# A two-layer transformer block on eight cores: one VectorE maximum over two PSUM banks instead of two, and where it stands in the queue

## Chip, cores and metric

The kernel runs on 8 cores of one Trainium2 chip. Every core takes one of the eight batch rows (256 tokens of width 256) through the whole network; nothing is exchanged between cores. The metric is the device time in microseconds of the slowest core.

## Reference

Four residual blocks follow each other: layer-0 cross attention with fp8-rounded inputs, a mixture-of-experts FFN, layer-1 cross attention with int8 rounding, and an adapter FFN. The change lies in the first. It has 16 heads of 128 columns in 8 groups, and each head has two softmaxes: its "own" one over the 256 tokens of the row and its "cross" one over 64 context rows.

```python
q  = _ln(linear(ln_out, wq));   k  = _ln(linear(ln_out, wk));   v = linear(ln_out, wv)
qx = _ln(linear(ln_out, wqx));  kx, vx = split(cond @ w_kv_x.T); kx = _ln(kx)
def _gqa(q, k, v):
    scores = jnp.einsum('bsghd,btgd->bghst', q, k) * scale
    p = jax.nn.softmax(scores, axis=-1)
    return jnp.einsum('bghst,btgd->bsghd', p, v)
core = _gqa(q, k, v)            # own:   256 x 256 per head
xout = _gqa(qx, kx, vx)         # cross: 256 x  64 per head
return quantised(concat(core, xout) / proj_smooth) @ wproj.T
```

## The kernel before

Each engine runs its own instruction queue in the order in which the code is written, and engines wait for each other by semaphores. The attention of layer 0 goes head by head. A head's 256 token rows are two row tiles of 128 (t = 0 and 1). The scores of tile t stand in one PSUM bank: 256 own columns and next to them 64 cross columns. There is one such pair of banks (`ps_s`), so the scores of a head overwrite those of the head before it, tile by tile, once ScalarE has read them.

What happens to head i, in the names of the code:

- TensorE, `scores(i)`: for each tile an own and a cross product (lines 797 and 798); the second raises `scores_done`.
- VectorE, `tops(i)`: for each tile a wait for `scores_done`, then the negated maximum of the 256 own columns (line 603) and of the 64 cross columns (line 604); the second raises `top_ready`.
- ScalarE, `exponentials(i)`: for each tile a wait for `top_ready`, then the exponentials of the own (line 359) and the cross columns (line 361), each with its row sum, which the profile lists as a second small instruction. The second raises `exp_ready`.
- VectorE, `probabilities(i)`: for each tile a wait for `exp_ready`, the reciprocals of the sums (line 611) and two multiplications (lines 613 and 614).
- TensorE transposes the probabilities (lines 811, 812), ScalarE copies them out (`probabilities_out`, lines 367 and 370), TensorE multiplies them with the values (`values_weighted`, lines 824 and 825), ScalarE scales the result (`over_smooth`, line 378), VectorE rounds it to fp8 (`output_rounded`, lines 476 and 478), and TensorE projects it (line 834).

A loop over steps n orders the queues. In step n TensorE does the scores of head n+1, the value products of head n−1, the transposes of head n and the projection of head n−3. VectorE does the maxima of head n+1, the rounding of head n−2, then the probabilities of head n+1. ScalarE does the exponentials of head n+1, the scaling of head n−1, then the copies of head n. Every second step also makes the queries of a later group: TensorE lines 702 and 783, ScalarE lines 345 and 351, VectorE lines 499, 503, 587 and 595, GpSimd lines 226 and 243. In many steps VectorE has work of later layers behind it as well (lines 1323 to 1349 and 1604).

Of the kernel before, what the change touches and what calls it, by code (L numbers as in the profile page):

```python
# [11 lines left out]
ALU = mybir.AluOpType  # L12
ACT = mybir.ActivationFunctionType
AX = mybir.AxisListType
# [3 lines left out]
B, S, SC, D, HD = 1, 256, 64, 256, 128  # L18
G, NH = 8, 16
KT = D // 128  # L20
TT = S // 128
# [51 lines left out]
def attention_layer0(nc, sem, sb, early_sb, ps, P, work, w_q, xs_parts, x, ctxT, x1, x1_ready, ident, minus_half,  # L73
# [47 lines left out]
    top = sb("top", [128, 2, TT, 2])  # L121
# [30 lines left out]
    ps_q, ps_s = ps[:, 0:2], ps[:, 2:4]  # L152
# [274 lines left out]
    def vector(dve, beside):  # L427
# [170 lines left out]

        def tops(i):
            s = i % 2  # L600
            for t in range(TT):
                dve.wait_ge(scores_done, TT * i + t + 1)
                nc.vector.tensor_reduce(top[:, s, t, 0:1], ps_s[:, t, 0:S], AX.X, ALU.max, negate=True)  # L603
                nc.vector.tensor_reduce(top[:, s, t, 1:2], ps_s[:, t, S:S + SC], AX.X, ALU.max, negate=True  # L604
                                        ).then_inc(top_ready, 1)

        def probabilities(i):
            s = i % 2
# [51 lines left out]
        for n in STEPS:  # L660
            if head(scored(n)):
                tops(scored(n))
            if (g := group_at(n, 4)) is not None and g != 1:
                query_variances()
            if n == -2:
                probabilities(0)
                query_statistics(1)
                query_variances()
                keys_out(1)
            if n == -1:  # L670
                query_shifts(1)
                queries_normalised(1)
            if head(n - 2):
                output_rounded(n - 2)
            if (g := group_at(n, 5)) is not None:
                query_statistics(g)

            if n >= 0 and head(scored(n)):
                probabilities(scored(n))
            if (g := group_at(n, 4)) is not None and g != 1:  # L680
                query_shifts(g)
                queries_normalised(g)
            beside(n)
# [1382 lines left out]
```

## Time and profile before

| | us |
|---|---|
| median of 3 runs | 186.67 (186.61 to 186.70) |
| the profiled execution | 186.71 |
| its span on the slowest core (core 2) | 185.0 |
| spans of the eight cores | 184.1 to 185.0 |
| the 16 heads' maxima | start 37.6, end 114.3 of the span |
| busy: PE, VectorE, ScalarE, GpSimd | 165.4, 139.7, 113.5, 52.4 |

The span runs from the first to the last instruction; the 1.7 us between it and the time lie outside of it. In the rows, PE is TensorE, DVE is VectorE, ACT is ScalarE and POOL is GpSimd; `a_top` are the maxima, `a_p` and `a_px` the own and cross exponentials, `a_total` the row sums, `ps` is PSUM.

### The profile page before, as it was taken

Reading aid. Unit: us, or ns where it says so; the run is one execution under the profiler, and the core shown is the slowest. Engines: PE = TensorE matmul, PEld = TensorE weight load, DVE = VectorE, ACT = ScalarE, POOL = GpSimd, SP = SyncE. Lnnn points to the kernel's source line nnn. Section 1 sums busy time; section 2 is a strip of 40 time slices with the busy share of each in tenths; the row PEclk is TensorE's granted clock in tenths of the full one; section 3 lists DMA queues with packets and bytes.
Section 4 is the critical chain, followed back from the end, with each engine's and each line's share of the span. In section 5 each row is a group of like instructions: output and inputs, shape, how many; then the busy total and the mean of one; then the engine's idle time right before and its main releaser. Section 6 shows DMA issues by size and latency. Waiting matters only on the chain.

```text
span 185.0 us, 3555 instructions; the slowest of 8 cores (184.1 to 185.0 us)
## 1 busy us (share of the span) xinstructions
PE 165.4 (89%) x1108; PEld 144.3 (78%) x1108; DVE 139.7 (76%) x524; ACT 113.5 (61%) x350; POOL 52.4 (28%) x87
## 2 busy tenths in 40 slices
PE   4999966897999999998998989798999999888870
PEld 4999644666999999997997978697999987586660
DVE  2647784786697997999999979586897948578461
ACT  3076418177789998779997999653554654442310
POOL 5900720527383444160707100001040202000500
PEclk9999999999999999999999999999999999999997
DMA  4799999989799911930000000000000000000001
GB/s 99 217 324 314 329 270 181 156 213 300 268 331 289 187 29 60 303 153 0 0 2 4 0 0 2 4 0 0 2 4 0 0 4 2 0 0 0 4 2 57
DMA packets 6343, 18.99 MB, mean 103 GB/s; under 512 B 1772, under 2 KB 3380, under 8 KB 5812
## 3 DMA queue, kind: packets, MB, share of 16 engines
q0 software_dynamic: 2016, 10.75, 22.6%
q1 hardware_dynamic: 4308, 8.01, 14.8%
q8 instruction: 9, 0.15, 0.3%
q14 instruction: 10, 0.08, 0.2%
HBM read 20.59 MB, written 0.26 MB: 113 GB/s over the span
## 4 chain that ended last, share of the span: by engine, by line
PE 55%; DVE 21%; ACT 14%; issue 6%; POOL 2%; DVEq 0%; ACTq 0%; POOLq 0%
PE ps L58 9%; PE ps L1738 7%; PE ps L702 7%; PE ps L1753 4%; ACT a_p L359 4%; PE ps L797 3%; PE ps L824 3%; ACT a_px L361 3%; PE ps L783 2%; PE ps L1789 2%; DVE a_top L603 2%; DVE work L595 2%; PE ps L811 2%; DVE a_q_stats L499 2%; PE ps L834 1%
## 5 line engine op out<-in xcount | busy, mean ns | idle before, releaser
L58 PE MATMUL ps<-ident 128*128 128x128 f32 x164 | 23.0, 301 | 2.6 <-POOL ident L251 2.6
L58 PEld LDWEIGHTS ps<-ident 128*128 128x128 f32 x164 | 22.2, 217 | 3.1 <-POOL ident L251 2.6
L226 POOL TENSOR_TENSOR a_q_rstd<-a_q_var,minus_half 128x8 f32<-128x8 f32 x8 | 13.4, 1681 | 32.5 <-DVE a_q_var L503 32.5
L359 ACT ACTIVATE a_p<-ps,a_top 128x256 f32<-128x256 f32 x32 | 15.2, 474 | 10.6 <-DVE a_top L604 10.5
L797 PE MATMUL ps<-work 128*128 128x256 f32 x64 | 20.0, 394 | 0.0
L824 PE MATMUL ps<-a_pT,work 128*128 128x256 f32 x64 | 17.5, 396 | 1.7 <-ACT a_pxT L370 1.7
L1130 POOL TENSOR_TENSOR late_rstd<-late_mv,minus_half 128x1 f32<-128x1 f32 x6 | 3.5, 586 | 53.1 <-DVE late_mv L1391 53.1
L1738 PE MATMUL ps<-w_q,xs_parts 128*128 128x256 f32 x100 | 17.0, 295 | 0.3 <-issue 0.3
L702 PE MATMUL ps<-w_q,xs_parts 128*128 128x256 f32 x128 | 17.2, 287 | 0.0
L702 PEld LDWEIGHTS ps<-w_q,xs_parts 128*128 128x128 f32 x128 | 15.9, 191 | 0.1
L603 DVE TENSOR_REDUCE a_top<-ps 128x1 f32<-128x256 f32 x32 | 13.4, 419 | 3.1 <-PE ps L798 2.3
L243 POOL TENSOR_SCALAR work<-work,a_q_rstd,a_q_shift 128x128 f32<-128x128 f32 x28 | 14.6, 533 | 3.0 <-DVE a_q_shift L587 3.0
L1738 PEld LDWEIGHTS ps<-w_q,xs_parts 128*128 128x128 f32 x100 | 13.6, 189 | 1.3 <-issue 0.4
L378 ACT ACTIVATE a_y<-ps,a_inv_smooth 128x256 bf16<-128x256 f32 x32 | 13.6, 490 | 0.8 <-PE ps L825 0.8
L824 PEld LDWEIGHTS ps<-a_pT,work 128*128 128x128 f32 x64 | 10.9, 190 | 3.3 <-ACT a_pxT L370 2.4
L798 PEld LDWEIGHTS ps<-a_kxT,work 128*128 128x128 f32 x64 | 12.1, 190 | 1.7
L613 DVE TENSOR_SCALAR a_p<-a_p,a_total 128x256 f32<-128x256 f32 x32 | 11.3, 354 | 1.1
L702 PE MATMUL ps<-a_w_kv,xs_parts 128*128 128x512 f32 x32 | 8.9, 411 | 3.6 <-ACT work L324 1.8
L1205 ACT ACTIVATE late_th<-ps,late_half 128x128 f32<-128x128 f32 x18 | 6.6, 368 | 7.3 <-PE ps L1738 5.4
L351 ACT ACTIVATE work<-ps,a_q_affine 128x512 f32<-128x512 f32 x14 | 10.1, 773 | 1.3 <-PE ps L783 1.2
L1753 PE MATMUL ps<-late_down,late_hT 128*128 128x256 f32 x36 | 10.7, 384 | 0.0
L702 PEld LDWEIGHTS ps<-a_w_kv,xs_parts 128*128 128x128 f32 x32 | 5.6, 188 | 6.5 <-issue 5.6
(238 smaller groups left out, 410.9 us busy)
## 6 DMA issues: line engine op xcount, KB each, us to landing
w_q<-in_w_q POOLq DMA_DIRECT2D x8, 512.0 KB, 10.4
late_up<-in_up SPq DMA_DIRECT2D x1, 2304.0 KB, 12.3
w_q<-in_up POOLq DMA_DIRECT2D x1, 2304.0 KB, 12.1
a_w_kv<-in_w_kv POOLq DMA_DIRECT2D x4, 512.0 KB, 15.1
a_w_kvx<-in_w_kvx SPq DMA_DIRECT2D x4, 512.0 KB, 13.9
a_w_out<-in_w_out POOLq DMA_DIRECT2D x1, 2048.0 KB, 30.9
late_down<-in_down SPq DMA_DIRECT2D x1, 1152.0 KB, 15.8
late_w_kv<-in_a_wkv SPq DMA_DIRECT2D x1, 512.0 KB, 13.7
```

Of the source, the lines that this page charges most:

```text
L58: nc.tensor.matmul(bank[:, 0:128], ident[:], ident[:], start=True, stop=True)
L226: nc.gpsimd.tensor_tensor(out, var, minus_half[0:rows, 0:columns], ALU.pow).then_inc(ready, 1)
L243: last = nc.gpsimd.tensor_scalar(q_norm[:, 0, cols], q_raw[:, g % 2, 0, cols], q_rstd[:, 0, j:j + 1], q_shift[:, j:j + 1], ALU.mult, ALU.add)
L359: nc.scalar.activation(p[:, s, t], ps_s[:, t, 0:S], ACT.Exp, bias=top[:, s, t, 0:1], accum_out=total[:, s, t, 0:1])
L378: last = nc.scalar.activation(y[:, i % 2, part * S:(part + 1) * S], ps_o[i][:, part, :], ACT.Copy, scale=inv_smooth[:, c:c + 1])
L603: nc.vector.tensor_reduce(top[:, s, t, 0:1], ps_s[:, t, 0:S], AX.X, ALU.max, negate=True)
L702: last = nc.tensor.matmul(out, part[:, kind, kt, rows], w[:, kt], start=kt + n == 0, stop=kt + n == KT)
L797: nc.tensor.matmul(ps_s[:, t, 0:S], qT[:, g % 2, 0, rows], kT[:, g, :], start=True, stop=True)
L798: nc.tensor.matmul(ps_s[:, t, S:S + SC], qT[:, g % 2, 1, rows], kxT[:, g % HALF_G, g // HALF_G], start=True, stop=True).then_inc(scores_do ...
L824: nc.tensor.matmul(ps_o[i][:, 0, :], v[:, k, cols], pT[:, s, k, :], start=k == 0, stop=k == TT - 1)
L1738: last = nc.tensor.matmul(ps[:, up_bank(u), 0:2 * HID], rows_part[:, t, kt], up_part[:, kt], start=kt + n == 0, stop=kt + n == KT + len(pa ...
L1753: nc.tensor.matmul(ps[:, SUM_BANKS[t], 0:D], hT[:, s], down[:, e], start=u % NE == 0, stop=u % NE == NE - 1).then_inc(down_done, 1)
```

## The change

The cross maxima of both tiles of a head are taken by one instruction, which reads 64 columns in each of the two banks and writes two numbers per partition. It stands between the two own maxima, and has the wait for the second tile's scores ahead of it. The semaphore `top_ready`, which counts tiles, rises behind this instruction and again behind the second own maximum.

```diff
         def tops(i):
             s = i % 2
-            for t in range(TT):
-                dve.wait_ge(scores_done, TT * i + t + 1)
-                nc.vector.tensor_reduce(top[:, s, t, 0:1], ps_s[:, t, 0:S], AX.X, ALU.max, negate=True)
-                nc.vector.tensor_reduce(top[:, s, t, 1:2], ps_s[:, t, S:S + SC], AX.X, ALU.max, negate=True
-                                        ).then_inc(top_ready, 1)
+            dve.wait_ge(scores_done, TT * i + 1)
+            nc.vector.tensor_reduce(top[:, s, 0, 0:1], ps_s[:, 0, 0:S], AX.X, ALU.max, negate=True)
+            dve.wait_ge(scores_done, TT * i + 2)
+            nc.vector.tensor_reduce(top[:, s, :, 1], ps_s[:, :, S:S + SC], AX.X, ALU.max, negate=True
+                                    ).then_inc(top_ready, 1)
+            nc.vector.tensor_reduce(top[:, s, 1, 0:1], ps_s[:, 1, 0:S], AX.X, ALU.max, negate=True
+                                    ).then_inc(top_ready, 1)
```

On VectorE's queue, the maxima of the last head (15) stand like this before, between a piece of later-layer work and the rounding of an earlier head:

```order
L1604 TENSOR_TENSOR w_q<-late_up,w_q 128x512
L603 TENSOR_REDUCE a_top<-ps 128x1 [waits a0_scores_done]
L604 TENSOR_REDUCE a_top<-ps 128x1
L603 TENSOR_REDUCE a_top<-ps 128x1 [waits a0_scores_done]
L604 TENSOR_REDUCE a_top<-ps 128x1
L476 TENSOR_SCALAR a_clipped<-a_y 128x512 [waits a0_out_done,a0_y_ready]
```

The same place of the changed kernel, where lines below the edit are numbered two higher:

```order
L1606 TENSOR_TENSOR w_q<-late_up,w_q 128x512
L602 TENSOR_REDUCE a_top<-ps 128x1 [waits a0_scores_done]
L604 TENSOR_REDUCE a_top<-ps 128x2 [waits a0_scores_done]
L606 TENSOR_REDUCE a_top<-ps 128x1
L476 TENSOR_SCALAR a_clipped<-a_y 128x512 [waits a0_out_done,a0_y_ready]
```

Four instructions became three, and the second wait for TensorE stands one instruction earlier: ahead of the instruction that lets ScalarE begin with the first tile. The other engines' queues are the same, and so is VectorE's apart from these 16 places. On ScalarE, what waits for the maxima is, in both kernels:

```order
L359 ACTIVATE a_p,a_total<-ps,a_top 128x256 [waits a0_top_ready,a0_pT_done]
L361 ACTIVATE a_px,a_total<-ps,a_top 128x64
L359 ACTIVATE a_p,a_total<-ps,a_top 128x256 [waits a0_top_ready]
L361 ACTIVATE a_px,a_total<-ps,a_top 128x64
L378 ACTIVATE a_y<-ps,a_inv_smooth 128x256 [waits a0_cat_ready,a0_pv_done]
```

Nothing moved here; the first wait is for the first count of a head, the second for its second.

## Rows read from the trace of the kernel before

**Rows 1.** The page: span, and busy time by engine.

```profile
span 185.0 us, 3555 instructions; the slowest of 8 cores (184.1 to 185.0 us)
PE 165.4 (89%) x1108; PEld 144.3 (78%) x1108; DVE 139.7 (76%) x524; ACT 113.5 (61%) x350; POOL 52.4 (28%) x87
```

**Rows 2.** The waits: waiter, released by, us in total, times, longest.

```profile
ACT a_p L359 <- DVE a_top L604: 10.5, 10, 4.0
```

**Rows 3.** Lines 603, 604: ns min/median/max. Timeline: another reduction (start, us).

```profile
L603 DVE TENSOR_REDUCE a_top<-ps x32: 408/418/426, 37.6 to 113.7; 128x1 f32<-128x256 f32 x32
L604 DVE TENSOR_REDUCE a_top<-ps x32: 208/215/218, 38.0 to 114.1; 128x1 f32<-128x64 f32 x32
...
75.09 0.68 DVE L1323 TENSOR_REDUCE late_w_amax<-late_w_raw 128x2 f32<-128x512 f32 x1
```

**Rows 4.** Timeline, head 12: start us, duration us, engine, line, [idle before <-releaser].

```profile
101.35 0.41 DVE L603 TENSOR_REDUCE a_top<-ps 128x1 f32<-128x256 f32 x1
...
101.68 0.21 DVE L604 TENSOR_REDUCE a_top<-ps 128x1 f32<-128x64 f32 x1
101.81 0.41 DVE L603 TENSOR_REDUCE a_top<-ps 128x1 f32<-128x256 f32 x1
101.99 0.47 ACT L359 ACTIVATE a_p<-ps,a_top 128x256 f32<-128x256 f32 x1 [1.38 <-DVE a_top L604]
...
102.27 0.31 DVE L476 TENSOR_SCALAR a_clipped<-a_y 128x512 f16<-128x512 bf16 x1
...
103.38 0.21 ACT L361 ACTIVATION_READ_ACCUMULATOR a_px<-ps,a_top 128x1 f32 x1
...
103.63 0.17 DVE L611 RECIPROCAL a_total<-a_total 128x2 f32<-128x2 f32 x1
```

**Rows 5.** The chain that ended last: head 8, then head 12 (start, us, what).

```profile
82.99 0.33 DVE a_top L603
83.32 0.13 DVE a_top L604
83.45 0.21 DVE a_clipped L476
...
101.76 0.14 DVE a_top L604
```

**Rows 6.** Timeline, heads 1 and 2.

```profile
48.66 0.47 ACT L359 ACTIVATE a_p<-ps,a_top 128x256 f32<-128x256 f32 x1 [0.18 <-DVE a_top L604]
...
48.73 0.42 DVE L603 TENSOR_REDUCE a_top<-ps 128x1 f32<-128x256 f32 x1
...
50.31 0.17 DVE L611 RECIPROCAL a_total<-a_total 128x2 f32<-128x2 f32 x1
...
51.18 0.16 DVE L587 SCALAR_TENSOR_TENSOR a_q_shift<-a_q_stats,a_q_rstd 128x4 f32<-128x4 f32 x1 [0.16 <-POOL a_q_rstd L226]
...
52.93 0.47 ACT L359 ACTIVATE a_p<-ps,a_top 128x256 f32<-128x256 f32 x1 [0.64 <-DVE a_top L604]
...
55.61 0.56 ACT L370 ACTIVATE a_pxT<-ps 64x128 f32<-64x128 f32 x2
...
56.28 1.08 PE L824 MATMUL ps<-a_pT,work 128*128 128x256 f32 x4
```

**Rows 7.** Timeline, head 6: the second tile's own maximum.

```profile
71.52 0.42 DVE L603 TENSOR_REDUCE a_top<-ps 128x1 f32<-128x256 f32 x1
```

**Rows 8.** Timeline, head 15, and TensorE's first work behind it.

```profile
113.35 0.33 PE L798 MATMUL ps<-a_kxT,work 128*128 128x64 f32 x2
113.40 0.21 DVE L604 TENSOR_REDUCE a_top<-ps 128x1 f32<-128x64 f32 x1
...
113.71 0.47 ACT L359 ACTIVATE a_p<-ps,a_top 128x256 f32<-128x256 f32 x1 [0.36 <-DVE a_top L604]
113.72 0.42 DVE L603 TENSOR_REDUCE a_top<-ps 128x1 f32<-128x256 f32 x1
...
117.01 0.66 PE L811 MATMUL ps<-ident,a_p 128*128 128x128 f32 x4 [0.99 <-ACT a_pxT L370]
```

## The prediction

> **What bounds the kernel now.** I read the page first: over a span of 185.0 us TensorE is busy for 165.4, VectorE for 139.7, ScalarE for 113.5 [rows 1]. In the stretch of the 16 heads (37.6 to 117 us) no engine bounds alone, so I went to the waits. ScalarE waits for the maxima ten times, 10.5 us in all, at the start of the own exponentials (line 359), and the releaser is the cross maximum, line 604 [rows 2]. By the timeline these are heads 0, 1, 2, 6, 7, 8, 10, 12, 14 and 15. So the moment that matters in a head is mostly not when VectorE has finished its four maxima, but when it has finished the first two.
>
> The chain that ended last says the same. From 47 to 71 us it runs along TensorE. From 71.5 to 117 us it goes back and forth between VectorE and ScalarE. For heads 7, 9, 10, 12 and 14 it crosses from the first tile's cross maximum to ScalarE, as at 101.76 [rows 5]. In heads 11 and 13 ScalarE's queue is the later one, whatever the maxima do. Only in head 8 does it run through all four maxima into VectorE's next work (82.99 to 83.45) [rows 5].
>
> Head 12 shows one lap [rows 4]: own maximum at 101.35, cross at 101.68, and ScalarE, idle for 1.38 us, starts at 101.99. Its last row sum ends at 103.59, and 0.04 us later VectorE takes the reciprocals (103.63). The second tile's maxima and the rounding (line 476, 102.27) lie beside ScalarE's work. A saving there is given back as waiting at line 611.
>
> **The new instruction.** 256 columns take 418 ns and 64 take 215 [rows 3]: 203 ns for 192 columns, 1.06 ns each, and 147 ns fixed. A queue moves on earlier: the next operation starts 0.33 us behind the own maximum's start and 0.13 behind the cross one's [rows 4], so the fixed part that holds the queue is 0.06 us. The changed operation reads 2 x 64 columns; nothing here reduces two rows out of two PSUM banks. The nearest row is line 1323, which makes two results per partition out of 512 columns in 0.68 us [rows 3]; 147 + 512 x 1.06 gives 0.69, so a second row costs nothing of its own there. I take 147 + 128 x 1.06 = 283 ns, and 0.20 us of the queue. Bounds: 215 ns, the present cross maximum, from below, and 430, two of them, from above.
>
> Four maxima took 0.92 us of the queue (101.35 to 102.27) [rows 4]; three take 0.33 + 0.20 + 0.33 = 0.86. VectorE saves 0.06 us a head, 1.0 in 16.
>
> [...]
>
> **What the change costs, by kind of passage.**
>
> 1. Both tiles' scores are there and the path goes to ScalarE: it starts behind 128 cross columns instead of 64, 283 − 215 = **+0.07 us**.
> 2. The path stays on VectorE through all maxima: **−0.06 us**.
> 3. VectorE waits for the second tile's scores. Before, the wait stood behind the first tile's cross maximum; now it stands ahead of what releases ScalarE. Head 15 has it [rows 8]: the first cross maximum starts at 113.40, the second tile's product (from 113.35) ends at 113.68, and the second own maximum starts at 113.72 rather than at 113.53. The new operation takes the start at 113.72, 0.32 us behind the old cross maximum's, and ends 0.07 later than that: ScalarE gets **+0.39 us**. VectorE's next work starts 0.20 + 0.33 behind the wait instead of 0.33 + 0.13: **+0.07 us**.
>
> **Head by head.** Queued behind the waiting instruction is the rest of VectorE's head; who waits is said with each.
>
> - Head 0: passage 1, ScalarE had been idle. +0.07; the next key transposes, and TensorE, start that much later.
> - Heads 1 to 5: TensorE leads, passage 3 stands in heads 1 and 3 to 5. Most of it disappears beside TensorE, not all. At head 1 ScalarE is released at 48.66, before the second own maximum at 48.73 [rows 6]; it gets 0.07 + 0.39 = 0.46 later. VectorE's reciprocals at 50.31 follow at once, and push the query work at 51.18, which had waited for GpSimd and leaves VectorE some 0.2 us ahead of it: about 0.24 late. So are the maxima of head 2; with passage 1 ScalarE starts at 52.93 + 0.31. From there it has no gap until its copies at 55.61, which end at 56.17, and TensorE starts at 56.28 [rows 6]. Of the 0.11 between I give the release 0.06 (from ScalarE to VectorE it took 0.04 in the lap above). Room for 0.05: TensorE is 0.26 late. ScalarE's further delay of head 4 (0.1) I take to find room before the next copies that TensorE waits for.
> - Head 6: passage 3 at 71.52 [rows 7], where the path goes on along VectorE: +0.07.
> - Heads 7, 9, 10 and 12: passage 1, four times +0.07 = 0.28. Head 8: −0.06. Heads 11 and 13: 0.
> - Heads 14 and 15: head 14's 0.07 delays VectorE, but head 15's second scores come from TensorE, released by ScalarE's copies of head 13. So they don't add: +0.39 for both. ScalarE has no gap after that until TensorE, idle for 0.99 us, starts at 117.01 [rows 8]. Behind it TensorE's queue is full and all of it moves.
>
> Sum: 0.26 + 0.07 + 0.28 − 0.06 + 0.39 = **+0.94 us**. The profiled execution took 186.71, its span 185.0 with 1.7 around it; the median is 186.67. So 187.65 against the one, **187.6** against the other, slower by 0.5%. What can be told from no change is 0.2%, 0.37 us (186.30 to 187.04).
>
> **Rivals.**
>
> *It costs little.* With the new operation at the lower bound, passage 1 is free, head 1's delay is 0.1 smaller and leaves 0.03 at TensorE, and head 8 gives at most 0.1 before ScalarE's queue is the later one. Head 15 keeps 0.32. Together about +0.25: **186.9**, not to be told from no change. For it: nothing in the rows has this shape. Against it: the three durations of rows 3 lie on one line over the columns, so 64 more should cost 0.07. Chance 0.17.
>
> *VectorE's saving decides.* If the path runs through all the maxima, as in head 8, every one of the ten heads from 6 to 15 gives 0.06: 0.6 us, **186.1**. This needs the VectorE passage in more than half of them, since a passage to ScalarE costs as much as one on VectorE saves, and head 15's wait not to show. For it: VectorE has work directly behind the maxima in every head, and releasers are inferred from semaphores. Against it: ScalarE was idle in front of the maxima in seven of these ten heads. Chance 0.11. [...]
>
> *Two banks are read like two operations.* At 430 ns passage 1 costs 0.215, head 8 loses 0.09, and head 1's and head 2's delays grow by 0.15 each: and head 15 0.15: some 1.5 more, **189.1**. Chance 0.07.
>
> My forecast has 0.65. Slower by over 0.2%: 0.65 + 0.07 = 0.72; within: 0.17; faster: 0.11. The range goes from 186.7, inside the first rival, to 188.5, for an operation between my price and the upper bound; faster (0.11) and two full operations (0.07) stay out.
>
> **What the profile after should show.** The new line at 283 ns (215 or 430 speak for the first and the third rival); VectorE's maxima in 0.86 us where scores are early; ScalarE's start 0.38 behind the new operation's start. At head 1 the operation starts where the second own maximum did, ScalarE 0.4 later. At head 15 VectorE waits for line 798 in front of the two-bank operation, and ScalarE starts about 0.9 later than 113.71, which the end of the span repeats. The TensorE copies wait at 56.28 should be new, of about 0.2 us. I am wrong if the shift at 113.71 is under 0.4, which would mean that ScalarE or VectorE had room on the way which the chain does not show, or if it is there and gone by the end.

## The result, and the profile after

The changed kernel took 187.47 us in the median (187.45 to 187.67, 5 runs) against 186.61 (186.38 to 186.70, 5 runs) of the kernel before on the same chip: 1.005 times, 95% interval 1.0035 to 1.0065, or +0.86 us. The forecast was 187.6, slower by 0.94. Five executions of the runs reported here took over 200 us, with some cores at a granted clock of 0.81 to 0.93 where the others show 0.99; medians and ratios leave them out.

The page of the changed kernel. Its slowest core is now core 1; the spans run from 184.4 to 185.8 us, against 184.1 to 185.0 [rows 1].

```profile
span 185.8 us, 3539 instructions; the slowest of 8 cores (184.4 to 185.8 us)
PE 165.6 (89%) x1108; PEld 144.3 (78%) x1108; DVE 139.0 (75%) x508; ACT 113.5 (61%) x350; POOL 52.4 (28%) x87
```

VectorE has 16 instructions and 0.7 us of work less, and the kernel is slower. The waits and the new line show where (waiter, releaser, us in total, times, longest; then ns min/median/max):

```profile
ACT a_p L359 <- DVE a_top L604: 11.5, 10, 4.1
```
```profile
L604 DVE TENSOR_REDUCE a_top<-ps x16: 275/283/292, 37.8 to 114.1; 128x2 f32<-128x128 f32 x16
its engine sat idle before it (us, times) until:
  PE ps L800: 1.3, 6
```

ScalarE waits ten times as before, but 11.5 us instead of 10.5 [rows 2]. The two-bank maximum takes 283 ns, and in front of it VectorE waits six times for TensorE, 1.3 us in all: heads 1, 3 to 6 and 15. The timeline has these lines for heads 1, 6, 12 and 15 (start us, us):

```profile
48.65 0.29 DVE L604 TENSOR_REDUCE a_top<-ps 128x2 f32<-128x128 f32 x1 [0.23 <-PE ps L800]
48.86 0.41 DVE L606 TENSOR_REDUCE a_top<-ps 128x1 f32<-128x256 f32 x1
48.98 0.47 ACT L359 ACTIVATE a_p<-ps,a_top 128x256 f32<-128x256 f32 x1 [0.57 <-DVE a_top L604]
...
71.64 0.29 DVE L604 TENSOR_REDUCE a_top<-ps 128x2 f32<-128x128 f32 x1 [0.23 <-PE ps L800]
71.85 0.41 DVE L606 TENSOR_REDUCE a_top<-ps 128x1 f32<-128x256 f32 x1
72.03 0.47 ACT L359 ACTIVATE a_p<-ps,a_top 128x256 f32<-128x256 f32 x1 [1.02 <-DVE a_top L604]
...
101.63 0.41 DVE L602 TENSOR_REDUCE a_top<-ps 128x1 f32<-128x256 f32 x1
101.97 0.28 DVE L604 TENSOR_REDUCE a_top<-ps 128x2 f32<-128x128 f32 x1
102.16 0.41 DVE L606 TENSOR_REDUCE a_top<-ps 128x1 f32<-128x256 f32 x1
102.33 0.47 ACT L359 ACTIVATE a_p<-ps,a_top 128x256 f32<-128x256 f32 x1 [1.46 <-DVE a_top L604]
102.50 0.38 DVE L476 TENSOR_SCALAR a_clipped<-a_y 128x512 f16<-128x512 bf16 x1
...
113.41 0.43 DVE L602 TENSOR_REDUCE a_top<-ps 128x1 f32<-128x256 f32 x1
...
113.69 0.33 PE L800 MATMUL ps<-a_kxT,work 128*128 128x64 f32 x2
114.06 0.29 DVE L604 TENSOR_REDUCE a_top<-ps 128x2 f32<-128x128 f32 x1 [0.23 <-PE ps L800]
...
114.45 0.47 ACT L359 ACTIVATE a_p<-ps,a_top 128x256 f32<-128x256 f32 x1 [0.69 <-DVE a_top L604]
...
117.74 0.66 PE L813 MATMUL ps<-ident,a_p 128*128 128x128 f32 x4 [1.38 <-ACT a_pxT L370]
```

Head 12: from the own maximum to ScalarE's start 102.33 − 101.63 = 0.70, before 0.64 [rows 4]; to VectorE's next work 0.87, before 0.92. Head 15: from the own maximum to ScalarE's start 1.04 (114.45 − 113.41), before 0.65: the cross maximum started 0.34 behind the own one, which has this line in the kernel before, and ScalarE 0.31 behind that [rows 8].

```profile
113.06 0.42 DVE L603 TENSOR_REDUCE a_top<-ps 128x1 f32<-128x256 f32 x1
```

A trace counts its time from a core's first instruction, and that comes up to 1.3 us earlier or later on one core than on another. So I compare starts in one way only: from the first maximum of head 0, on the same core, to the first own exponentials of head h (line 359), as a mean over the eight cores. Within a kernel the cores agree on it to 0.1 us or better. The shift against the kernel before:

| head | 0 | 1 | 2 | 4 | 6 | 7 | 8 | 9 | 10 | 11 | 12 | 14 | 15 | TensorE's first work after |
|---|---|---|---|---|---|---|---|---|---|---|---|---|---|---|
| after | 0.07 | 0.46 | 0.28 | 0.43 | 0.66 | 0.41 | 0.45 | 0.39 | 0.46 | 0.43 | 0.49 | 0.56 | 0.88 | 0.87 |

The 0.87 is still there at the end of the span. What is large at heads 1, 4 and 6 goes back, because TensorE or VectorE leads there and not ScalarE; what head 15 adds doesn't.

### The profile page after: what moved, and what is told of

Same layout as the page of the kernel before. It is cut to its first block, busy times and chain, and to the rows that moved or that the text cites. A ratio compares the mean times of both kernels' runs of the same rounds, so it can differ in the third digit from the quotient of the medians.

```text
span 185.8 us, 3539 instructions; the slowest of 8 cores (184.4 to 185.8 us)
## 1 busy us (share of the span) xinstructions
PE 165.6 (89%) x1108; PEld 144.3 (78%) x1108; DVE 139.0 (75%) x508; ACT 113.5 (61%) x350; POOL 52.4 (28%) x87
## 4 chain that ended last, share of the span: by engine, by line
PE 57%; DVE 17%; ACT 16%; issue 5%; POOL 2%; DVEq 0%; POOLq 0%; ACTq 0%
PE ps L58 9%; PE ps L1740 7%; PE ps L704 7%; PE ps L1755 4%; ACT a_p L359 4%; PE ps L826 4%; PE ps L799 3%; ACT a_px L361 3%; PE ps L785 2%; PE ps L1791 2%; PE ps L813 2%; DVE work L595 2%; PE ps L836 2%; PE ps L827 2%; ACT work L351 1%
## 5 line engine op out<-in xcount | busy, mean ns | idle before, releaser
L359 ACT ACTIVATE a_p<-ps,a_top 128x256 f32<-128x256 f32 x32 | 15.2, 474 | 11.5 <-DVE a_top L604 11.5
L813 PE MATMUL ps<-ident,a_p 128*128 128x128 f32 x64 | 9.7, 273 | 1.4 <-ACT a_pxT L370 1.4
```

The lines of the kernel that those rows point to most:

```text
L359: nc.scalar.activation(p[:, s, t], ps_s[:, t, 0:S], ACT.Exp, bias=top[:, s, t, 0:1], accum_out=total[:, s, t, 0:1])
L813: nc.tensor.transpose(ps_pT[:, k, rows], p[:, s, t, k * 128:(k + 1) * 128], ident[:])
```

## The experiments

Two accounts compete with the forecast's (that a delay or a saving counts on the engine to which a head's path goes): that the waits standing earlier are the whole cost, and that the length of VectorE's queue decides. The times of the runs, each against the kernel before on the same chip, and the shifts, counted as above:

| kernel | median us | ratio (95% interval) | head 6 | 7 | 8 | 9 | 10 | 11 | 12 | 14 | 15 |
|---|---|---|---|---|---|---|---|---|---|---|---|
| wait earlier, nothing merged | 187.25 | 1.0034 (1.0021 to 1.0047) | 0.45 | 0.26 | 0.26 | 0.26 | 0.26 | 0.26 | 0.26 | 0.26 | 0.58 |
| merged in heads 0, 7 to 14 | 186.91 | 1.0016 (1.0008 to 1.0025) | 0.08 | 0.14 | 0.19 | 0.12 | 0.19 | 0.17 | 0.23 | 0.30 | 0.23 |
| merged in heads 1 to 6, 15 | 187.31 | 1.0039 (1.0026 to 1.0052) | 0.60 | 0.28 | 0.27 | 0.28 | 0.27 | 0.31 | 0.31 | 0.30 | 0.69 |
| merged in heads 8, 11, 13 | 186.65 | 1.0002 (0.9993 to 1.0011) | 0.00 | 0.00 | 0.07 | −0.06 | −0.05 | 0.01 | 0.01 | 0.01 | 0.01 |
| joint maximum | 186.04 | 0.9964 (0.9951 to 0.9977) | −0.12 | −0.18 | −0.27 | −0.39 | −0.46 | −0.48 | −0.55 | −0.61 | −0.61 |
| added operation behind | 187.70 | 1.0052 (1.0038 to 1.0065) | 0.13 | 0.26 | 0.41 | 0.54 | 0.70 | 0.83 | 1.00 | 1.00 | 1.00 |
| added operation ahead | 188.09 | 1.0076 (1.0062 to 1.0089) | 0.45 | 0.45 | 0.59 | 0.72 | 0.86 | 0.99 | 1.12 | 1.26 | 1.32 |
| added behind the variances | 187.11 | 1.0027 (1.0014 to 1.0041) | 0.00 | 0.14 | 0.17 | 0.30 | 0.32 | 0.45 | 0.47 | 0.46 | 0.46 |

The medians of the kernel before were 186.55 for the first three rows and the joint maximum, 186.60 for the merge in heads 8, 11, 13 and the operations behind and ahead, and 186.61 for the last row. Only the interval of the merge in heads 8, 11 and 13 holds 1.

**The wait earlier, nothing merged.** Against the kernel before, shortened:

```diff
-                nc.vector.tensor_reduce(top[:, s, t, 1:2], ...).then_inc(top_ready, 1)   # tile 0: behind its own maximum
+            dve.wait_ge(scores_done, TT * i + 2)
+            nc.vector.tensor_reduce(top[:, s, 0, 1:2], ps_s[:, 0, S:S + SC], ...).then_inc(top_ready, 1)
```

> Four maxima as before, none merged; only the wait for the second tile's scores moves ahead of the first tile's cross maximum. Theory (a passage costs what it delays on the engine that the path goes to): nothing in heads 0 and 7 to 14, about +0.1 by head 5, +0.13 at head 6, where the path stays on VectorE, +0.3 at head 15: +0.5 us, 187.1. Rival 'the waits are everything': the whole +0.87 of the change, 187.5. Rival 'the length of VectorE's queue decides': four operations of the same length, no change, 186.6.

Its head 15 on the slowest core (core 3):

```profile
112.89 0.42 DVE L602 TENSOR_REDUCE a_top<-ps 128x1 f32<-128x256 f32 x1
...
113.17 0.33 PE L801 MATMUL ps<-a_kxT,work 128*128 128x64 f32 x2
113.54 0.23 DVE L604 TENSOR_REDUCE a_top<-ps 128x1 f32<-128x64 f32 x1 [0.23 <-PE ps L801]
...
113.86 0.47 ACT L359 ACTIVATE a_p<-ps,a_top 128x256 f32<-128x256 f32 x1 [0.68 <-DVE a_top L604]
```

The old cross maximum starts 0.65 behind the own one instead of 0.34, and head 15 goes from 0.26 to 0.58: +0.32, as computed. Heads 7 to 14 add nothing. So the wait's place costs 0.58 of the 0.87: most, not all; and the length of VectorE's queue, unchanged here, is not the cause of these 0.58.

**Merged only where both scores are early.** Against the changed kernel; the shortened part holds the maxima of the kernel before:

```diff
+            if not (i == 0 or 7 <= i <= 14):
+                ...
+                return
```

> The two-bank maximum only in heads 0 and 7 to 14, where both tiles' scores are there early; the other heads as before. Theory: +0.07 at heads 0, 7, 9, 10, 12 and 14 each, -0.06 at head 8, 0 at 11 and 13: +0.3 us, 186.95. 'The waits are everything': 0, 186.6. 'The length of VectorE's queue decides': nine times -0.06, 186.1.

0.07 at head 0, 0.06 to 0.07 at heads 7, 10, 12 and 14, −0.02 over heads 8 and 9 together (forecast +0.01) and −0.02 at head 11: within 0.03 the passages as priced. At head 15 it is 0.23, not 0.30: head 14's passage is lost before head 15, whose scores don't depend on it. No wait was added in any of these heads, so the waits alone are refuted.

**Merged only where VectorE waits.** The same edit with the condition `1 <= i <= 6 or i == 15` for the merged form.

> The complement: the two-bank maximum only in heads 1 to 6 and 15, where VectorE waits for TensorE. Theory: +0.2 by head 5, +0.07 at head 6, +0.39 at head 15: +0.6 us, 187.2; nothing in heads 7 to 14. 'The waits are everything': +0.87, 187.5. 'The length of VectorE's queue decides': -0.4, 186.2.

0.28 at head 7, of which 0.21 stood at heads 2 and 3 already (that is TensorE's delay) and 0.07 came at head 6; +0.39 at head 15. The two halves make 0.69 + 0.23 = 0.92 against 0.87 for the whole change.

**Merged in heads 8, 11 and 13.** The same edit again, other condition.

> The two-bank maximum only in heads 8, 11 and 13. Theory: -0.06 at head 8, where the path runs through all maxima, 0 at the two others, where ScalarE's own queue is later: -0.06 us, too little for the times, to be seen in the trace as an average over the cores. 'The length of VectorE's queue decides': -0.18. 'The waits are everything': 0.

The one place where the merged form saves is real: 0.06 less at heads 9 and 10. At head 11 it is gone, and what takes it is head 11's own merge. Counted like the table, VectorE begins head 11's maxima 0.05 earlier than in the kernel before, and ScalarE's work ahead of the exponentials (line 351) starts 0.06 earlier; yet the exponentials start 0.01 later. They start 0.37 behind the two-bank operation (core 7), where in the kernel before they start 0.30 behind the cross maximum (second block, core 2):

```profile
96.52 0.42 DVE L609 TENSOR_REDUCE a_top<-ps 128x1 f32<-128x256 f32 x1
96.86 0.28 DVE L611 TENSOR_REDUCE a_top<-ps 128x2 f32<-128x128 f32 x1
97.23 0.47 ACT L359 ACTIVATE a_p<-ps,a_top 128x256 f32<-128x256 f32 x1
```
```profile
97.06 0.21 DVE L604 TENSOR_REDUCE a_top<-ps 128x1 f32<-128x64 f32 x1
97.36 0.47 ACT L359 ACTIVATE a_p<-ps,a_top 128x256 f32<-128x256 f32 x1
```

So the maxima release ScalarE in head 11 too, in this run and in the kernel before, and the merge there costs its 0.07. The run as a whole shows that the length of VectorE's queue does not decide: it is 0.06 shorter in three heads, and the time is the same. Whether head 8's 0.06 alone would reach the end, no run shows.

**One joint maximum per tile.**

```diff
-                nc.vector.tensor_reduce(top[:, s, t, 0:1], ps_s[:, t, 0:S], AX.X, ALU.max, negate=True)
-                nc.vector.tensor_reduce(top[:, s, t, 1:2], ps_s[:, t, S:S + SC], AX.X, ALU.max, negate=True
+                nc.vector.tensor_reduce(top[:, s, t, 0:1], ps_s[:, t, 0:S + SC], AX.X, ALU.max, negate=True
                                         ).then_inc(top_ready, 1)
```

> One maximum per tile over its 320 columns, own and cross together, in place of two; both softmaxes of a row subtract this joint maximum, which cancels in each of them. A duration of 147 + 320 x 1.06 = 486 ns, 0.40 us of the queue. Theory: ScalarE is released 0.06 earlier and VectorE's queue is 0.12 shorter, so -0.06 at heads 0, 7, 9, 10, 12, 14 and 15 at most, -0.12 at head 8, -0.06 at head 6: -0.5 us, 186.1. 'The length of VectorE's queue decides': ten times -0.12, 185.4. 'The waits are everything': 0, 186.6.

```profile
L603 DVE TENSOR_REDUCE a_top<-ps x32: 473/484/493, 37.6 to 113.1; 128x1 f32<-128x320 f32 x32
```
```profile
ACT a_p L359 <- DVE a_top L603: 9.8, 9, 3.9
```

484 ns, as priced. It also merges two operations, but along a tile, so ScalarE is released earlier and nothing waits for a second tile: 0.06 sooner at head 0, 0.18 at head 2, still 0.12 at head 6, then 0.61 by heads 14 and 15, of which 0.59 is left at the end of the span. By the times it is 0.4% faster than the kernel before. It leans on the joint maximum being near enough to each of the two that no row of exponentials vanishes, which held for these inputs.

**One operation more, behind or ahead.**

```diff
+                if t:          # behind;  "if not t:" for ahead
+                    nc.vector.tensor_reduce(top_again[:], ps_s[:, t, S:S + SC], AX.X, ALU.max, negate=True)
                 nc.vector.tensor_reduce(top[:, s, t, 1:2], ps_s[:, t, S:S + SC], AX.X, ALU.max, negate=True
```

> The kernel before with one more maximum over the 64 cross columns of the second tile in every head, its result unused, between the second tile's own and cross maxima: 0.13 us of VectorE's queue, behind what releases the first exponentials. Theory: hidden where the path goes to ScalarE; +0.13 at heads 6 and 8, 0.05 by head 5, up to 0.1 at head 11, where the maxima and ScalarE's queue end almost together: +0.3 to +0.45 us, 186.9 to 187.05. 'The length of VectorE's queue decides': ten times 0.13, 187.9, the same as with the operation ahead. 'The waits are everything': 0.

> The same added operation, on the first tile, between its own and cross maxima: 0.13 us ahead of what releases ScalarE. Theory: +0.13 at heads 0, 7, 8, 9, 10, 12, 14 and 15, 0.1 from heads 1 and 2, nothing at head 6, where it lies in VectorE's wait for TensorE: +1.1 us, 187.7, over twice the cost of the same operation behind. 'The length of VectorE's queue decides': +1.3, as behind. 'The waits are everything': 0.

Here my account fell short, and 'the length of VectorE's queue decides' came nearer. Ahead costs 1.32 at head 15, somewhat over what I expected. But behind costs 1.00, not 0.3 to 0.45: 0.13 at head 1 and 0.13 to 0.17 at every head from 6 to 11, each seen one head later, so not only where the chain ran along VectorE. The chain of the kernel with the operation behind shows a path that I had not looked at, at head 7 (core 0):

```profile
78.04 0.09 DVE a_q_var L504
...
78.28 1.68 POOL a_q_rstd L227
79.96 0.02 issue
79.98 0.16 DVE a_q_shift L588
80.14 1.03 DVE work L596 x4
```

In heads 7, 9 and 11 the variances of the next queries stand directly behind the maxima, GpSimd raises them to a power for 1.7 us, and VectorE waits for that. In the kernel before, this path was there too, just not the last one (timeline, head 7):

```profile
77.67 0.16 DVE L503 TENSOR_SCALAR a_q_var<-a_q_stats 128x8 f32<-128x8 f32 x1
...
77.99 1.66 POOL L226 TENSOR_TENSOR a_q_rstd<-a_q_var,minus_half 128x8 f32<-128x8 f32 x1 [6.59 <-DVE a_q_var L503]
...
79.50 0.25 DVE L614 TENSOR_SCALAR a_px<-a_px,a_total 128x64 f32<-128x64 f32 x1
79.69 0.16 DVE L587 SCALAR_TENSOR_TENSOR a_q_shift<-a_q_stats,a_q_rstd 128x4 f32<-128x4 f32 x1
```

GpSimd ends at 79.65, VectorE is through with the probabilities, which follow ScalarE, some 0.17 behind 79.50, and the next step starts at 79.69. The path over ScalarE and the one over GpSimd meet at VectorE within 0.05 us.

**The operation added behind the variances instead.**

```diff
+            if head(scored(n)):   # behind query_variances()
+                nc.vector.tensor_reduce(top_again[:, 0:1], ident[:, 0:64], AX.X, ALU.max, negate=True)
```

> The kernel before with one more maximum over 64 columns (of the identity matrix in SBUF, result unused) in every head, now one place later than with the operation behind: after the variances of the queries (line 503), which heads 7, 9 and 11 have directly behind their maxima and GpSimd's power (1.7 us, line 226) waits for. The new theory for the cost of the operation behind: in heads 7, 9 and 11 its 0.13 us went through GpSimd, whose power ends within 0.1 us of VectorE's probabilities and ScalarE's exponentials; in heads 6, 8 and 10 through VectorE. Then here heads 7, 9 and 11 are free and 6, 8 and 10 cost as before: +0.4 to +0.5 us at head 15, 187.05. Rival 'VectorE's queue alone': the operation costs the same wherever it stands behind the maxima, 0.13 in each of heads 6 to 11: +1.0 at head 15, 187.6.

```profile
77.59 0.17 DVE L504 TENSOR_SCALAR a_q_var<-a_q_stats 128x8 f32<-128x8 f32 x1
77.66 0.22 DVE L667 TENSOR_REDUCE a_top_again<-ident 128x1 f32<-128x64 f32 x1
...
77.91 1.69 POOL L227 TENSOR_TENSOR a_q_rstd<-a_q_var,minus_half 128x8 f32<-128x8 f32 x1 [6.71 <-DVE a_q_var L504]
```

0.14, 0.13 and 0.13 from heads 6, 8 and 10, 0.02 to 0.03 from heads 7, 9 and 11: 0.46 at head 15, as the corrected account has it, and not the rival's 1.0. Head 1, which has the variances behind its maxima as well, costs 0.01 here and 0.13 with the operation behind. So one more maximum of some 0.21 us on the same queue costs 1.32, 1.00 or 0.46, by what stands behind it. (The last one reads SBUF and not PSUM, and lasts 0.22.)

## Why the prediction was right

- **The price of the new operation**: forecast 283 ns and one operation's fixed part for two banks; measured 283 [rows 3 for the line it was drawn from]. Both rivals that needed another price (215, 430) are out.
- **Passage to ScalarE, +0.07**: measured 0.07 at head 0 and 0.06 to 0.07 at heads 7, 10, 12 and 14 in the kernel that merges only where both scores are early. Shown by that run.
- **Wait ahead of the release, +0.39**: measured 0.39 at head 1 on top of head 0's (0.46 − 0.07), 0.39 at head 15 when only the late heads are merged, 0.32 of it by the wait alone. Shown by two runs. In the full change head 15 adds 0.32 over head 14, since head 14's passage does not add, as foreseen.
- **TensorE 0.26 late through head 2's copies**: the changed kernel has the copies and the product that waits for them (core 1):

```profile
55.75 0.56 ACT L370 ACTIVATE a_pxT<-ps 64x128 f32<-64x128 f32 x2
...
56.36 1.13 PE L826 MATMUL ps<-a_pT,work 128*128 128x256 f32 x4
```

  The copies end at 56.31 and TensorE starts 0.05 later; before, the gap was 0.11 [rows 6]. By the shifts, TensorE's delay is 0.66 − 0.39 = 0.27 at head 6, and head 6's first maximum, which waits for TensorE, starts 0.27 later.
- **Head by head**: the forecast's running sums are 0.40 at head 7, 0.41 at 9, 0.48 at 10, 0.55 at 12 and 0.94 at 15; measured 0.41, 0.39, 0.46, 0.49 and 0.88. The 0.06 too much comes in at two places: 0.02 of head 7's passage is lost before head 8's first maximum (0.41 at head 7's exponentials, 0.39 there), and 0.03 goes back at head 11, where ScalarE's queue, late by head 10's passage, now comes last.
- **Head 8, −0.06**: right as a local saving, shown by the run that merges there. That it reaches the end is not shown, since the merge in head 11 takes it back in the same run.
- **Heads 11 and 13, 0**: the numbers held, but the one for head 11 by luck. The forecast had ScalarE's queue as the later one there, "whatever the maxima do". The rows of head 11 show the maxima as the later one in the kernel before, and in the run with head 8 the merge in head 11 cost 0.07. It cost nothing in the full change because head 10's passage had made ScalarE's queue late by then.
- **The rival of VectorE's saving** is refuted by the wait alone (same queue, slower) and by the merge in heads 8, 11 and 13 (shorter queue, same time).
- **What was wrong in the reasoning**: that the maxima behind the first release lie beside ScalarE's work, which I took for room. A saving there is given back, so the sum held. But there is no room for a delay: in heads 7, 9 and 11 GpSimd's path, which the prediction has for head 1 alone, ends within 0.05 us of the others, and head 10, which the prediction gives to ScalarE, cost 0.13 through VectorE as well. Had the change lengthened the second half of the maxima, the forecast would have missed by about 0.6, as it did for the operation added behind.

## What to carry to other kernels

Ask of a merged instruction not only how much queue it saves but whom its parts release: merging puts the earlier result at the later input's time. Here merging what one consumer needs together (own and cross of a tile) paid, and merging what arrives apart (two tiles) cost. And look for paths that end almost together: here, where they ended within some 0.1 us of each other, a delay on any of them counted almost in full, and the chain of the profile showed only the last of them.

## What the runs showed of the hardware beyond that

- Reductions out of PSUM over 64, 2 x 64, 256 and 320 columns took 215, 283, 418 and 484 ns: within 2 ns on one line, 1.06 ns a column on 147 ns, with no price for the second bank.
- The three kernels with an added operation and its small SBUF tensor lost another 0.10 us behind head 15 (0.46 there and 0.56 at the end, 1.00 and 1.10, 1.32 and 1.43), in steps of some 0.03 us near 140, 147 and 172 us. Why was not looked into.
